# Gathering the last batch head by head, with its attention between its own last gathers

**Profile.** One profiled execution on the slowest core, in us unless ns is written; L12 is line 12 of the kernel. 1 busy time (PEld: TensorE's weight loads), 2 busy tenths in 40 slices (PEclk: granted clock), 3 DMA queues, 4 the chain that ended last, 5 costly groups with the idle time before them and its releaser, 6 DMA issues.

```text
span 10635.9 us, 120921 instructions
## 1 busy us (share of the span) xinstructions
PE 7473.1 (70%) x35104; PEld 6095.6 (57%) x35104; DVE 5874.2 (55%) x23054; ACT 4372.8 (41%) x11010; POOL 7823.5 (74%) x8218
## 2 busy tenths in 40 slices
PE   4677777777667777677766777676777776677666
PEld 3465556555556655555655566555665555556554
DVE  5465555565555665555655555655556655546522
ACT  2344444444444444444444444444444444444441
POOL 5777777777777777777777777777777777777771
PEclk7787888888888888887888888878888788888886
DMA  3333333333333333333333333333333333333330
GB/s 102 106 107 104 108 107 108 108 107 106 108 108 107 107 105 108 108 108 107 108 105 108 108 108 108 106 105 108 107 108 108 105 108 108 108 108 106 105 106 24
DMA packets 439243, 1115.81 MB, mean 105 GB/s; under 512 B 139222, under 2 KB 174297, under 8 KB 438490
## 3 DMA queue, kind: packets, MB, share of 16 engines
q0 software_dynamic: 393216, 1074.27, 34.1%
q1 hardware_dynamic: 45274, 32.91, 1.0%
HBM read 1102.45 MB, written 4.19 MB: 104 GB/s over the span
## 4 chain that ended last, share of the span: by engine, by line
POOL 66%; issue 23%; PE 7%; ACT 2%; DVE 1%; DMA 1%; POOLq 0%; ACTq 0%; DVEq 0%
POOL ring L436 66%; PE bank L609 3%; PE wide L609 3%; ACT ring L465 1%; DMA ring<-in_tables,idx 1%; POOLq L432 0%; PE wide L734 0%; PE wide L809 0%; ACT att L530 0%; POOLq L433 0%; ACT att L455 0%; ACT qp L455 0%; ACT att L528 0%; PE wide L716 0%; DVE sim L1075 0%
## 5 line engine op out<-in xcount | busy, mean ns | idle before, releaser
L436 POOL DMA_INDIRECT ring<-in_tables,idx x8192 | 7817.5, 954 | 2596.7 <-issue 2566.0
L609 PE MATMUL bank<-ring,ident 128*128 128x256 f32 x16384 | 4663.9, 450 | 1520.9 <-ACT ring L465 1520.5
L465 ACT ACTIVATE ring<-ring,wgt 128x256 f32<-128x256 f32 x8192 | 3375.2, 495 | 4475.2 <-DMA ring<-in_tables,idx 4445.6
L609 PEld LDWEIGHTS bank<-ring,ident 128*128 128x128 f32 x16384 | 3701.8, 231 | 2378.5 <-ACT ring L465 1610.9
L970 DVE COPY kv<-bank 128x256 f32<-128x256 f32 x512 | 215.8, 422 | 1355.5 <-PE bank L609 1339.2
L455 ACT ACTIVATE att<-wide 128x512 f32<-128x512 f32 (+2 forms) x384 | 231.7, 604 | 1066.9 <-PE wide L609 636.0
L1097 DVE TENSOR_TENSOR att<-wide,causal 128x384 f32<-128x384 f32 x256 | 130.8, 552 | 737.7 <-PE wide L609 734.0
L1075 DVE TENSOR_TENSOR sim<-sim,bank 128x800 f32<-128x800 f32 x512 | 505.1, 987 | 17.7
L1077 DVE TENSOR_REDUCE fidx<-sim 128x16 f32<-128x800 f32 x512 | 504.7, 986 | 17.8
L1072 DVE TENSOR_TENSOR sim<-fpf,bank 128x800 f32<-128x800 f32 x512 | 502.9, 982 | 9.1
L734 PE MATMUL wide<-ident,att 128*128 128x128 f32 x768 | 131.0, 316 | 521.1 <-DVE att L1114 521.1
(11 more groups left out here) (245 smaller groups left out, 8759.3 us busy)
## 6 DMA issues: line engine op xcount, KB each, us to landing
ring<-in_tables,idx POOLq DMA_INDIRECT x8192
adja<-in_adj SPq DMA_DIRECT2D x32, 256.0 KB, 3.0
adjc<-in_adj SPq DMA_DIRECT2D x32, 256.0 KB
xa<-in_x SPq DMA_DIRECT2D x32, 128.0 KB, 2.2
out_x<-res SPq DMA_DIRECT2D x32, 128.0 KB
in_s<-in_inT SPq DMA_DIRECT2D x1, 2336.0 KB
fcd_s<-in_fcdT SPq DMA_DIRECT2D x1, 1024.0 KB
hout_s<-in_houtT SPq DMA_DIRECT2D x1, 1024.0 KB
```

The lines of the kernel that those rows point to most:

```text
L436: pool.indirect_dma_start(out=ring[:, n % RING, k, :], out_offset=None, in_=tables, in_offset=bass.IndirectOffsetOnAxis(ap=idx[p][:, t, s: ...
L465: last = act.activation(ring[:, n % RING, k, :], ring[:, n % RING, k, :], ACT.Copy, scale=wgt[p][:, t, s:s + 1])
L609: return pe.matmul(out_, lhsT, rhs, start=start, stop=stop)
```

**Old kernel.**

- time, median of 3 runs: 10635.55 us (10632.81 to 10654.77)
- the profiled execution's own time: 10638.24 us
- its span: 10635.9 us
- GpSimd busy: 7823.5 us (74%)
- TensorE matmul busy: 7473.1 us (70%)
- VectorE busy: 5874.2 us (55%)
- ScalarE busy: 4372.8 us (41%)
- chain that ended last: GpSimd 66%, issue 23%, TensorE 7%, ScalarE 2%
- granted TensorE clock, mean: 0.817

**Task.**

```python
def _L0_ffn_ref(x, Wq_pk, pk_keys, Wq, keys_table, values_table, Wo):
    b, n, d = x.shape
    q = (x @ Wq).reshape(b, n, HEADS, DIM) * DIM ** (-0.5)
    kv_scores, indices = _pk(x, Wq_pk, pk_keys)
    ind = indices + offsets[None, None, :, None]
    k = jnp.einsum('bnhk,bnhkd->bnhd', kv_scores, keys_table[ind])
    v = jnp.einsum('bnhk,bnhkd->bnhd', kv_scores, values_table[ind])
    sim = jnp.einsum('bihd,bjhd->bhij', q, k)
    sim = jnp.where(causal, sim, neg)
    attn = jax.nn.softmax(sim, axis=-1)
    out = jnp.einsum('bhij,bjhd->bhid', attn, v)
    return out.transpose(0, 2, 1, 3).reshape(b, n, HEADS * DIM) @ Wo

x = x + _L0_gnn_ref(_layernorm(x, axis=-1), adj, ...)    # "front" of a batch, with the choice of keys
x = x + _L0_ffn_ref(_layernorm(x, axis=-1), ...)         # gather, then the first part of "back"
x = x + _L1_gnn_ref(_layernorm(x, axis=-1), adj, ...)    # "back"
x = x + _L1_ffn_ref(_layernorm(x, axis=-1), ...)         # "back"
```

**Change tried.** In the last batch alone, chunk j is tile j % 2 of head j // 2 instead of tile j // 8 of head j % 8. A fourth stage, C, is the back of the last batch, and its letters stand in the LAST_... strings among the last letters G; what is left of it runs after them. TensorE waits for the chunks of each attention group rather than for all 16. On TensorE the last letter B now stands after the 24th of the 32 letters G; before, it stood after the 29th.

```diff
--- before.py
+++ after.py
@@ -19,11 +19,11 @@
 FIRST_PE = "FFFFFFFFFFFGGGGGG"
 FIRST_DVE = "FFFFFFFFFFFFFFFFFFFFFFFFFFFFFFFFFFFFFGFFFFFFGFFFFGFF"
 ORDER_ACT = "GGBBBGBBBFFGFBGBGBFGBFFGBFFGBFGGBFBGBGGBBGGBGFGBGBBGBGFBGGFGBBBGGBGBBGGBBGBGGBBF"
-LAST_ACT = "GGBBBGBBBGBBGBGBGBGBGBGBGBGBGBGGBGBBGBGBGBGGGBBBGBGBBGBBGBGGGBGBGG"
+LAST_ACT = "GGBBBGBBBGBBGBBGBGBGBGBBGBGBGGBBBGBGBGBGGBBBGBGBBGBBGBGGBGBGCCCCCGCCCGCGCCGCCGCG"
 ORDER_PE = "GBGBBBFBGFGFBGBFBGBFGBFFBFBGBFGBGFBGBGBGGBBBGBGBGBGGBBGGFBGGGBBGGGGBGBGBGBGBBB"
-LAST_PE = "GBGBBBGBGBBBGBGBGBBGBGBGBBGBGBGBBGBGBGBGBGBGBGGBGBGGBGBGBGBBGBGBGGG"
+LAST_PE = "GBGBBBGBGBBBGBBGBBGBGBGBBBGBGBBGBGBBGBGBGBGGBBGGBGBGBBBGBGBGGCCCGCCCGCCGCCGCCCGCCG"
 ORDER_DVE = "BFFFGBGBFFBBBGBBGFBFFFFGFFBFFFGFBFBGFBFBBFFFFFGBBBBGFFBFBGFFBGFFFGFFFFFFFBGBBFFBFBFGGBFBFFGFFFB"
-LAST_DVE = "BGBBGBBBGBGBBGBBBGBBBGBGBBBGBBBGGBBBGBBGBBGBGG"
+LAST_DVE = "BBBGBBBGBGBBGBBBBBBGBGBBBGBBBGBBBGBBGBBGBGGCCCGCCCGCCCCG"
 
 
 def build_program(nc, x, adj, nodemask, tables, w0T, b0, wqpk, keysT, wq, wo, w1, bt,
@@ -244,6 +244,14 @@
         arrived = [ctx.enter_context(nc.semaphore(f"arrived{i}")) for i in range(RING)]
         block = ctx.enter_context(nc.Block())
 
+        def is_last(b):
+
+            return isinstance(b, int) and b == NB - 1
+
+        def chunk(b, j):
+
+            return (j % T, j // T) if is_last(b) else divmod(j, H)
+
         def after(b, first):
 
             return not isinstance(b, int) or b > first
@@ -254,14 +262,19 @@
 
         def run_batches(eng, first, order, last, setup, front, gather, back,
                         opening=None, closing=None):
-            def take_turns(letters, F=iter(()), B=iter(()), G=iter(())):
+            def take_turns(letters, F=iter(()), B=iter(()), G=iter(()), C=iter(())):
                 for letter in letters:
-                    next(dict(F=F, B=B, G=G)[letter], None)
+                    next(dict(F=F, B=B, G=G, C=C)[letter], None)
 
             def nothing_left(*stages):
                 assert all(next(stage, END) is END for stage in stages), "turns are missing"
                 if closing:
                     closing()
+
+            def last_back():
+                if opening:
+                    opening(NB, 0, True)
+                yield from back(NB - 1, 1)
 
             END = object()
             F, G = front(0, 0), gather(0, 0)
@@ -282,12 +295,10 @@
                     nothing_left(F, B, G)
             if opening:
                 opening(NB - 1, 1, True)
-            B, G = back(NB - 2, 0), gather(NB - 1, 1)
-            take_turns(last, B=B, G=G)
+            B, G, C = back(NB - 2, 0), gather(NB - 1, 1), last_back()
+            take_turns(last, B=B, G=G, C=C)
             nothing_left(B, G)
-            if opening:
-                opening(NB, 0, True)
-            for _ in back(NB - 1, 1):
+            for _ in C:
                 pass
 
 
@@ -420,7 +431,7 @@
 
             def gather_batch(b, p):
                 for j in range(CH):
-                    t, h = divmod(j, H)
+                    t, h = chunk(b, j)
                     if h == 0:
                         pool.wait_ge(S["idx_ready"], b * 2 + (t + 1))
                         pool.sem_inc(S["pool_turn"], 1)
@@ -456,7 +467,7 @@
 
             def gather(b, p):
                 for n in range(CH * PARTS):
-                    t, h, part = n // (H * PARTS), n // PARTS % H, n % PARTS
+                    (t, h), part = chunk(b, n // PARTS), n % PARTS
                     act.wait_ge(S["f_weights"], b * 2 + (t + 1))
                     full = 16 * KP
                     act.wait_ge(arrived[n % RING], b * (CH * PARTS // RING * full) + (n // RING + 1) * full)
@@ -707,7 +718,9 @@
                     last.then_inc(S["c_qT_ps"], 1)
                 for g in range(4):
                     yield
-                    if g == 0:
+                    if is_last(b):
+                        pe.wait_ge(S["chunk_saved"], b * CH + 2 * T * (g + 1))
+                    elif g == 0:
                         pe.wait_ge(S["chunk_saved"], b * CH + CH)
                     if g or after(b, 0):
                         pe.wait_ge(S["c_oT"], b * 4 + g)
```

**Forecast.** The run was taken as bound by gather issue on GpSimd (66% of the chain of waits), the change touching only the end. 49.6 us off the tail less 36 us of slip gives about 14 us off: 10622 us, range 10600 to 10646.

**After the run.** New time over old: 0.9984, so close to no change.

| | before | with the change |
|---|---|---|
| median, 19 runs each | 10635.55 us (10623.41 to 10654.77) | 10615.75 us (10603.55 to 10632.83) |
| ratio to before | | 0.9984, 95% interval 0.9978 to 0.999 |
| span of the profiled execution | 10635.9 us | 10611.2 us |
| GpSimd busy | 7823.5 us | 7817.2 us |
| TensorE matmul busy | 7473.1 us | 7467.5 us |

What follows compares the result with a forecast made beforehand.

Steps and rivals of the forecast that it cites:

- What leaves the tail: After the last added part: queries and three of four attention groups run before it, taking 64.3 - 14.7 = 49.6 us off.
- How much later the last part is added: Last six parts share fixed orders with three attention groups: 97 us against 61.5 us, so the last part slips about 36 us.
- 6 us hidden: From the 26th part added to the last: of 103 us of parts and attention, 6 us taken as overlapped, leaving 97 us.
- the 3.3 and 6.2 us named: Cost of one part in the last batch: 3.3 us of scaling and up to 6.2 us of adding; six about 54 us.
- The ring keeps GpSimd issuing: During the last six parts: the ring of four parts should keep GpSimd issuing gathers while the last part slips.
- The indices of the second tile cost nothing: Early in the last batch: second tile's indices are ready at 10117, about when the third part is issued; nothing counted.
- The way to a slower kernel: Batch before leaves PSUM no earlier, so the new stage starts some 40 us later; kernel near 10662 us; slower 0.15.

**Why the prediction was right.**

The main cause of the measured outcome: moving the queries and three of the four attention groups (two heads each) of the last batch took 50.1 us out of the tail, the time behind its last gather, and 36.5 us of that came back, because in the fixed order of the engines those groups and the last six parts of the gather (8 gathers each) mostly wait for one another. The kernel went from 10635.55 to 10615.75 us, ratio 0.9984 (0.9978 to 0.999), that is 17 us by the ratio; 10622 us was forecast, 14 us less than before.

- **What leaves the tail.** Forecast 49.6 us (64.3 us of queries and four groups, less one group). Measured from the last part added to the product with Wo: 65.3 us before, 15.2 us after, 50.1 us less. Right.
- **How much later the last part is added.** Forecast 36 us: about 103 us of work between parts 26 and 32, of which 6 us hidden, against 61.5 us before. Measured: 94.8 us between them (10366.84 to 10461.59) against 61.4 us, and part 26 itself 3.2 us later against the last gather; together the last part is added 48.9 us after the last gather is issued and not 12.4 us, 36.5 us. Right in kind, and close in size with some luck. The 6 us hidden were a guess: scaling and adding the six parts took 54.8 us, with 50.1 us of attention 104.9 us, so about 10 us were hidden. And that part 26 would be later was not foreseen. The two misses are of opposite sign. (Six parts at the 3.3 and 6.2 us named would have been 57 us and not 54; the 6.2 was called an upper bound.) The reason has been tested. With the same groups and parts in another order, three parts in the softmax waits and the last two together behind the third group, the kernel took 10592.16 us (ratio 0.9956, 0.9943 to 0.997) and the 48.9 us fell to 16.6 us. So all but 4.2 us of the slip is the order, and the clock that comes with it, and not the work.
- **The ring keeps GpSimd issuing.** Right, with little to spare: from the last batch's queries to the last gather GpSimd issues every 1.25 us. The last part may use its place in the ring once part 28 is added, which was so at 10402.20; its first gather was issued at 10403.93, 1.7 us later. The last parts then lie in the ring, unscaled.
- **The indices of the second tile cost nothing.** Right, and closely. The timeline of the kernel with the change:

```profile
10107.92 0.95 POOL L447 DMA_INDIRECT ring<-in_tables,idx  x1 [0.30 <-issue]
10108.89 0.23 DVE L1093 CAST idx<-fidx 128x128 uint32<-128x128 f32 x1
10109.17 0.95 POOL L447 DMA_INDIRECT ring<-in_tables,idx  x1 [0.30 <-DVE idx L1093]
```

  The first gather of the second tile starts 1.25 us after the gather in front of it, the usual distance, and 0.05 us after the indices are written.
- **The way to a slower kernel.** It needed batch 30 to hold PSUM as long as before. It did not: its result was added 52.9 us before the last gather was issued, where it had been 8.4 us. With five parts fewer between its steps, at about 10 us each, it came 44.5 us earlier: that fits steps paced by arriving parts, though no run tests it by itself. With this shorter chain and the new chunk order alone, and none of the last back beside the gathers, the kernel took 10632.41 us, ratio 1.0 (0.9991 to 1.0009) to the kernel before: in itself neither good nor bad within that interval.
- **What the forecast left out.** The price of a part differs with the order. Four of the six were added in 6.2 to 6.6 us in the new stage, one in 5.6 and the last in 3.7, with a granted clock of 0.75 of 2.4 GHz on average; with three of them in the softmax waits the first took 6.3 us and the other five 3.6 to 3.7 each, with 0.94. The forecast had taken up to 6.2 us, a value at the lower clock, and so the sum came out; a denser order would have needed the other value. The last 2.3 us of the 15.9 lie behind the attention: from the product with Wo to the end it was 136.7 us before and 134.4 us after, and that product alone took 3.85 us instead of 6.31. Over the runs it is 6.3 to 6.5 us in three of the five kernels and 3.85 us in two, and the early attention is in one of those two and not in the other, so this is not the change's doing.

In the order of the change, a third of the early groups would have done as well. With only the queries and the first group beside the gathers the kernel took 10614.52 us, ratio 0.9981 (0.9972 to 0.999). Parts with nothing between them need less time than the 10 us in which the next one arrives (three were added in 10.5 us), so four parts behind one group catch up and the last one is added 11.6 us after its last gather. In the order of the change the second and third group found no such slack: together they put 37.3 us in front of the last part and took 32.4 us from behind it. With three parts in the softmax waits there was room for all three groups: that kernel is 40 us faster than before by the medians (10592.16 against 10632.31 us), 47 us by the ratio.

**What to carry to other kernels.**

Work moved from behind the last arrival to before it gains only what it doesn't delay: find which slack takes it up. Where engines follow a fixed order, put the other stream's work where the first one waits for another engine (here between the scores and the probabilities, on ScalarE one step earlier), and not at the end of a chain of steps, where the waits of both add up. And move early no more than the slack of that order holds: in the order of the change one group gained all that three did, and with three parts in the softmax waits three groups gained more than twice that (ratios 0.9981 and 0.9956).

**What the runs showed of the hardware.**

TensorE's granted clock, which is 1.2 or 2.4 GHz at any moment and whose mean is given here as a share of 2.4 GHz, differed between two orders of the same work. In the new stage TensorE was busy for 57% of the time (53.1 of 93.8 us) with waits of up to 7.7 us, and the granted clock was 0.75 on average; with three parts in the softmax waits it was busy for 70% (42.3 of 60.6 us) and the clock was 0.94. In these two kernels sixteen matmuls of 128x256 took 5.6 to 6.6 us where TensorE had waited 4 us or more for them, and 3.6 to 3.7 us where it had waited at most 1.7 us. Over the stretch the higher clock gave 10.8 us, about as much as the fewer waits for softmax (10.1 us) and less than those for scaling (14.8 us). The Trainium skill, "TensorE: Matmul & The Clock Gate", Part 1 (The HAM clock gate), says that the clock is gated according to how busy TensorE has been of late; these two orders agree with that.

The mean busy share of a stretch does not tell the clock, though. In the kernel before, from part 26 added to the last part, TensorE was busy for 79% of the time, with waits of at most 4.5 us, and the clock was 0.75 (us, busy time of TensorE, weight loads, VectorE, ScalarE and GpSimd, granted clock, DMA share, GB/s):

```profile
10372.50:10433.90 61.40, 48.65 (x220) 40.78 (x220) 7.20 (x24) 20.54 (x50) 37.91 (x40) 0.75 0.32 94
```

There a part took 5.4 us after a wait of only 0.9 us. The busy time itself is longer at the lower clock, so the share is in part an effect of it. No run here changed the clock alone: that the longer waits lowered it in the new stage is read from two stretches, is not borne out by this third one, and is not shown.
